# Factor split before the first norm, a norm read from SBUF, four banks for the last sums, earlier expert loads and unpadded V

### What is the reference?

```python
z = layernorm(x)
qu, qv = z @ u.T * SCALE, z @ v.T * SCALE          # 16 heads of 64 channels
p = sigmoid(einsum("bcsr,bctr->bcst", qu, qv))
g = (einsum("bcst,bctr->bcsr", p, qv) @ u + einsum("bcst,bcsr->bctr", p, qu) @ v) * SCALE
x1 = x + g
y = layernorm(x1)
dense = ffn(y + rmsnorm(causal_attention(y @ wq, y @ wk, y @ wv) @ wo))   # 16 heads of 16
sparse = rmsnorm(top2_of_8_experts(y, softmax(y @ router)))
out = x1 + dense + sparse
```

### What was edited?

Six things change:

- `stage_factors` runs before the first `stage_layernorm`. The loads of u, v and of the first batch's rows are issued at its start, and the wait for its stores is moved to the end of the norm. Its records stay allocated through the norm.
- The last batch's `total` is allocated outside `stage_pairs`, and the second norm reads it there. The store of that part of x1 remains; its wait is moved to the norm's end.
- The last turn's four sums (`g_job`) go to four PSUM banks: `misc` and three of `f_ps`.
- The 18 loads of expert weights are issued in the second norm instead of in the qkv stage, ahead of the norm's own stores.
- V is stored as 16 values for each head instead of 16 values and 16 ones.
- Attention fills the ones by a memset of its four windows, and loads V with four DMAs per turn, one for each head.

```diff
-def stage_layernorm(nc, name, src, zh, zl, z_keep, z_rows, ident, early, first, ntok):
+def stage_layernorm(nc, name, zh, zl, z_keep, z_rows, ident, loaded, early, late, first, ntok):
...
-        rows = sb("rows", [P, tiles, D])
+        rows, rows_in = loaded
...
-            for c in range(PARTS):
-                if c >= 2:
-                    sp.wait_ge(vars_done, c - 1)
-                sp.dma_start(rows[:, c * per:(c + 1) * per, :],
-                             src_t[:, c * per:(c + 1) * per, :]).then_inc(rows_in[c % 2], 16)
             start_early(sp, early)
             if z_keep is not None:
...
                 sp.wait_ge(z_kept, 16 * PARTS)
 
+            for done, count in late:
+                sp.wait_ge(done, count)
...
-                dve.wait_ge(rows_in[c % 2], 16 * (c // 2 + 1))
+                if rows_in is not None:
+                    dve.wait_ge(rows_in, 16)
...
@@ stage_factors
+            start_early(sp, early)
             for c in range(pairs):
                 sp.wait_ge(nat_low, c + 1)
                 sp.wait_ge(turned_low, c + 1)
                 sp.dma_start(packed[c], rec[:, c, :, :].rearrange("p r d -> p (r d)").bitcast(F32)).then_inc(stored, 16)
-            sp.wait_ge(stored, 16 * pairs)
...
@@ stage_pairs
+        def sum_of(turn, g):
+
+            return misc[:, :] if turn + 1 < TURNS or g == 0 else f_ps[:, g - 1, 0, :]
...
-            pool.wait_ge(x1_out, 16 * batches)
...
-                misc_free(("G", turn, g))
+                if turn + 1 < TURNS or g == 0:
+                    misc_free(("G", turn, g))
+                ps = sum_of(turn, g)
...
-                nc.vector.tensor_tensor(part, misc[:, :].rearrange("p (j d) -> p j d", j=2), part,
+                nc.vector.tensor_tensor(part, sum_of(turn, g).rearrange("p (j d) -> p j d", j=2), part,
                                         ALU.add).then_inc(misc_read, 1)
...
@@ stage_qkv
-        v_rows = [sb(f"v_rows{i}", [P, 4, HEADS, 2 * HD], F32) for i in range(2)]
+        v_rows = [sb(f"v_rows{i}", [P, 4, HEADS, HD], F32) for i in range(2)]
...
             sp.sem_inc(stored, 16)
-            start_early(sp, early)
...
-            for i in range(2):
-                nc.gpsimd.memset(v_rows[i][:, :, :, HD:], 1.0).then_inc(ones_set, 1)
...
@@ stage_attention
-                sp.dma_start(v_win[slot][:, :, :], v_src.rearrange("(t p) n -> p t n", p=P)).then_inc(v_in[slot], 16)
+
+                for h in range(4):
+                    sp.dma_start(v_win[slot][:, :, 2 * HD * h:2 * HD * h + HD],
+                                 v_src[:, HD * h:HD * (h + 1)].rearrange("(t p) n -> p t n", p=P)).then_inc(v_in[slot], 16)
...
             for slot in range(2):
-                sp.wait_ge(set_up[slot], 2)
+                sp.wait_ge(set_up[slot], 3)
                 load(slot, slot)
...
+            for i in range(2):
+                nc.gpsimd.memset(v_win[i][:, :, :], 1.0).then_inc(set_up[i], 1)
             nc.gpsimd.memset(mask[:, :], 0.0).then_inc(mask_set, 1)
...
+                nc.gpsimd.memset(v_win[i][:, :, :], 1.0).then_inc(set_up[i], 1)
...
@@ seq_preln
+            early += [(rows[:, :, :], x[0:seq, :].rearrange("(t p) d -> p t d", p=P), rows_in)]
+            used, stored = stage_factors(nc, inner, early, nat, factors_in, ident, packed, pairs)
+            spent += used + [factors_in, rows_in]
+            spent += stage_layernorm(nc, "ln1", zh, zl, None, None, ident, (rows, rows_in), [], [stored], 0, seq)
...
+                early += [(expert_raw[:, e, i, :, :], w, expert_in[e]) for e in range(EARLY_EXPERTS)
+                          for i, w in enumerate(expert_sources(sources, e))]
+                stage_layernorm(nc, "ln2", zh, zl, y_rows[done:, :], y_kept[:, done // P:, :], ident, (total, None), early,
+                                [x1_stored], done, seq)
```

More of the change, by code:

```diff
@@ L76, in stage_layernorm @@
         turned = ctx.enter_context(nc.psum_tensor(name + "_turned", [P, BANKS, CHUNK], F32))
-        rows_in = [sem(f"rows_in{i}") for i in range(2)]
         stats_done, vars_done = sem("stats_done"), sem("vars_done")
@@ L82, in stage_layernorm @@
         block = ctx.enter_context(nc.Block())
-        src_t = src.rearrange("(t p) d -> p t d", p=P)
         @block.sync
         def _(sp):
-            for c in range(PARTS):
-                if c >= 2:
-                    sp.wait_ge(vars_done, c - 1)
-                sp.dma_start(rows[:, c * per:(c + 1) * per, :],
-                             src_t[:, c * per:(c + 1) * per, :]).then_inc(rows_in[c % 2], 16)
             start_early(sp, early)
@@ L188, in stage_layernorm, with stage_factors @@
     return spent
-def stage_factors(nc, nat, factors_in, ident, packed, pairs):
+def stage_factors(nc, held, early, nat, factors_in, ident, packed, pairs):
+    rec = held.enter_context(nc.sbuf_tensor("factor_records", [P, pairs, 8, D], F32R))
     with ExitStack() as ctx:
-        rec = ctx.enter_context(nc.sbuf_tensor("factor_records", [P, pairs, 8, D], F32R))
         turned = ctx.enter_context(nc.psum_tensor("factor_turned", [P, 2, CHUNK], F32))
@@ L244, in _, with stage_pairs @@
                                         rec[:, c, 0:3:2, :].bitcast(F32), ALU.subtract).then_inc(turned_low, 1)
-    return spent
-def stage_pairs(nc, x, x1, y_rows, zh, zl, packed, ident, spent, routing, cleared, batches, seq, pairs):
+    return spent, (stored, 16 * pairs)
+def stage_pairs(nc, x, x1, y_rows, total, zh, zl, packed, ident, spent, routing, cleared, batches, seq, pairs):
     SCALE = 0.03125
@@ L310, in stage_pairs @@
         msg_low = sb("msg_low", [P, 2, seq], F32R)
-        total = sb("total", [P, BLK, D], F32)
         zeros = sb("zeros", [P, D], F32)
@@ L489, in g_job @@
                         for lhs, rhs in ((msg_high, f), (msg_high, f + 1), (msg_low, f)):
-                            last = nc.tensor.matmul(misc[:, j * D:(j + 1) * D], lhs[:, kind, tok],
+                            last = nc.tensor.matmul(ps[:, j * D:(j + 1) * D], lhs[:, kind, tok],
                                                     w[slot][:, rhs, :], start=(n == 0), stop=(n == 5))
@@ L696, in _ @@
                 add_g(TURNS - 1, g)
-    return own
+    return own, (x1_out, 16 * batches)
 HEADS = 16
@@ L702, with stage_qkv @@
 BIG = -1.0e37
-def stage_qkv(nc, held, zh, zl, raw, w_in, early, routing, ready, z_rows, scattered, qk_high, qk_low, v_aug, ident, ntok):
+def stage_qkv(nc, held, zh, zl, raw, w_in, routing, ready, z_rows, scattered, qk_high, qk_low, v_tok, ident, ntok):
     CH = ntok // CHUNK
@@ L725, in stage_qkv @@
         v_t = sb("v_t", [P, 2, CHUNK], F32)
-        v_rows = [sb(f"v_rows{i}", [P, 4, HEADS, 2 * HD], F32) for i in range(2)]
+        v_rows = [sb(f"v_rows{i}", [P, 4, HEADS, HD], F32) for i in range(2)]
         ps = ctx.enter_context(nc.psum_tensor("qkv_ps", [P, 6, CHUNK], F32))
         v_ps = ctx.enter_context(nc.psum_tensor("qkv_v_ps", [P, 2, CHUNK], F32))
-        w_rounded, w_split, ones_set = sem("w_rounded"), sem("w_split"), sem("ones_set")
+        w_rounded, w_split = sem("w_rounded"), sem("w_split")
         proj_ready, high_ready, low_ready = sem("proj_ready"), sem("high_ready"), sem("low_ready")
@@ L747, in _ @@
                     sp.wait_ge(v_ready, 1 + c * 2 + 2)
-                    sp.dma_start(v_aug.rearrange("(t p) n -> p t n", p=P)[:, bass.ds(c * 4, 4), :],
+                    sp.dma_start(v_tok.rearrange("(t p) n -> p t n", p=P)[:, bass.ds(c * 4, 4), :],
                                  v_rows[par][:, :, :, :].rearrange("p t h e -> p t (h e)")).then_inc(stored, 16)
@@ L815, in _ @@
                                         ALU.subtract).then_inc(w_split, 1)
-            dve.wait_ge(ones_set, 2)
             with dve.Fori(0, CH // 2, 1) as half:
@@ L828, in _ @@
                         dve.wait_ge(turned, 1 + c * 2 + ct + 1)
-                        nc.vector.tensor_copy(v_rows[par][:, :, ct * 8:ct * 8 + 8, 0:HD],
+                        nc.vector.tensor_copy(v_rows[par][:, :, ct * 8:ct * 8 + 8, :],
                                               v_ps[:, ct, :].rearrange("p (t h e) -> p t h e", t=4, h=8)
@@ L832, in stage_qkv, with stage_attention @@
     return stored, 16 + 48 * CH
-def stage_attention(nc, qk_high, qk_low, v_aug, o_raw, ident, waited, batches, seq):
+def stage_attention(nc, qk_high, qk_low, v_tok, o_raw, ident, waited, batches, seq):
     HQ = HEADS // 4
@@ L895, in rows @@
                         return d[base + hq * 64:base + hq * 64 + 64, b * seq:(b + 1) * seq]
-                    v_src = v_aug[b * seq:(b + 1) * seq, hq * P:(hq + 1) * P]
+                    v_src = v_tok[b * seq:(b + 1) * seq, hq * 64:(hq + 1) * 64]
                 else:
@@ L900, in rows @@
                         return d[bass.ds(hq * 64 + base, 64), bass.ds(b * seq, seq)]
-                    v_src = v_aug[bass.ds(b * seq, seq), bass.ds(hq * P, P)]
+                    v_src = v_tok[bass.ds(b * seq, seq), bass.ds(hq * 64, 64)]
```

(34 more changed lines are left out.)

### Where does the old version spend its time?

One profiled execution on the slowest core, in us unless ns is written; L12 is line 12 of the kernel. 1 busy time (PEld: TensorE's weight loads), 2 busy tenths in 40 slices (PEclk: granted clock), 3 DMA queues, 4 the chain that ended last, 5 costly groups with the idle time before them and its releaser, 6 DMA issues. The chain is left out here.

```text
span 3663.8 us, 54251 instructions
## 1 busy us (share of the span) xinstructions
PE 3411.0 (93%) x19977; PEld 2049.4 (56%) x19977; DVE 1381.3 (38%) x3243; ACT 1727.4 (47%) x2456; POOL 322.4 (9%) x410
## 2 busy tenths in 40 slices
PE   5999999999999999999999999378979999988997
PEld 3555555555555555555555555257845555557886
DVE  3222221222221122222122221425468778776565
ACT  3454444454444454445444544225526556554433
POOL 0010000000100000100000100150011111112211
PEclk9999999999999999999999999688969999999998
DMA  7000000100000100000100000494344334432212
GB/s 264 12 29 12 18 18 12 41 30 24 29 18 12 41 29 24 24 18 18 35 18 29 24 18 1 135 329 133 104 90 71 61 58 70 71 102 80 69 59 79
DMA packets 141117, 211.47 MB, mean 58 GB/s; under 512 B 12736, under 2 KB 105824, under 8 KB 139872
## 3 DMA queue, kind: packets, MB, share of 16 engines
q1 hardware_dynamic: 132576, 183.17, 18.2%
q0 software_dynamic: 8320, 25.17, 2.1%
HBM read 130.42 MB, written 77.59 MB: 57 GB/s over the span
## 5 line engine op out<-in xcount | busy, mean ns | idle before, releaser
L585 ACT ACTIVATE probs<-f_ps 128x1024 f32<-128x1024 f32 x1024 | 979.3, 1025 | 1103.0 <-PE f_ps L462 1103.0
L474 PE MATMUL acc<-probs,nat 128*64 128x512 f32 x4096 | 963.3, 602 | 0.0
L474 PEld LDWEIGHTS acc<-probs,nat 128*64 128x64 f32 x4096 | 259.8, 136 | 497.9 <-issue 386.6
L462 PE MATMUL f_ps<-uv_high 64*128 64x512 f32 x2048 | 443.5, 429 | 0.0
L1058 ACT ACTIVATE att_probs<-att_st 128x1024 f32<-128x1024 f32 (+3 forms) x388 | 297.5, 812 | 268.6 <-PE att_st L987 268.3
L462 PE MATMUL f_ps<-uv_low,uv_high 64*128 64x512 f32 x2048 | 403.7, 390 | 0.0
L462 PE MATMUL f_ps<-uv_high,uv_low 64*128 64x512 f32 x2048 | 401.4, 388 | 0.0
L970 PE MATMUL att_s<-att_k_stack,att_q_stack 96*128 96x512 f32 x836 | 300.6, 409 | 42.1 <-DMA att_q_stack<-qk_low 21.5
L1093 DVE CUSTOM_DVE_ANT_0 att_unused<-att_s,att_mask 128x128 bf16<-128x128 f32 (+3 forms) x554 | 254.8, 485 | 92.7 <-PE att_s L970 88.9
L637 DVE TENSOR_TENSOR total<-misc,total 128x512 f32<-128x512 f32 x128 | 88.6, 692 | 516.4 <-PE misc L490 516.4
L616 DVE TENSOR_SCALAR proj<-misc 128x512 f32<-128x512 f32 x128 | 88.6, 692 | 486.8 <-PE misc L502 486.8
(11 more groups left out here) (233 smaller groups left out, 4367.2 us busy)
## 6 DMA issues: line engine op xcount, KB each, us to landing
w<-packed_factors SPq DMA_DIRECT2D x64, 512.0 KB, 3.8
sorted_rows<-zeros SPq DMA_DIRECT2D x72, 128.0 KB, 2.1
moe_rows<-sorted_rows SPq DMA_DIRECT2D x72, 128.0 KB, 2.0
sorted_out<-moe_res SPq DMA_DIRECT2D x72, 128.0 KB, 1.7
att_k_stack<-qk_high SPq DMA_DIRECT2D x36, 256.0 KB, 6.7
att_q_stack<-qk_high SPq DMA_DIRECT2D x72, 128.0 KB, 5.8
att_v_win<-v_aug SPq DMA_DIRECT2D x18, 512.0 KB, 9.4
packed_factors<-factor_records SPq DMA_DIRECT2D x8, 1024.0 KB, 8.9
```

The costliest lines, as they stand in the source:

```text
L462: last = nc.tensor.matmul(f_ps[:, RUN_OF[s][1], h, :], mine[part, kind, part_rows], other[part, 1 - kind, cols], start=(n == 0), stop=(n = ...
L474: last = nc.tensor.matmul(acc[h * R:(h + 1) * R, :], nat[par][:, kind, blk, h * R:(h + 1) * R], probs[:, n % 2, i, h, :], start=(blk == 0) ...
L585: nc.scalar.activation(probs[:, n % 2, i, :, :], f_ps[:, i, :, :], ACT.Sigmoid).then_inc(probs_ready, 1)
```

### What were the times without the change?

| what | value |
|---|---|
| median of 3 runs | 3664.54 us |
| the profiled execution, its own time | 3665.61 us |
| its span | 3663.8 us |
| busy PE / ACT / DVE / POOL | 3411.0 / 1727.4 / 1381.3 / 322.4 us |
| hardware DMA queue | 132576 packets, 183.17 MB, 18.2% of 16 engines |
| slice 2381 to 2473 us (of 40 equal slices) | PE busy 7 tenths, DMA 9 tenths |
| V loads of attention (att_v_win) | 18 issues of 512 KB, 9.4 us to land |
| loads of six experts' weights | 18 issues, on the queue 2364.95 to 2376.72 us |

### Did it help?

The edit hardly moved the run time (-0.37%).

The changed kernel takes 3651.74 us (median of 7 runs, 3646.91 to 3656.98), the kernel before 3664.54 us (7 runs, 3662.96 to 3668.71): 12.8 us less, ratio 0.9963 (95% interval 0.9951 to 0.9974). The profiled execution took 3650.17 us, with a span of 3648.4 us.

A forecast was written before the change was run, and what follows sets the result against it. The kernel was taken as one chain of stages with barriers, each change acting at its own stage: -5.5 + 1 - 17 + 3 = -18.5 us, so 3646 us, range 3624 to 3662.

The forecast's parts named there:

- Four banks: End of the pairs: four PSUM banks for the last sums take away three waits of PE for VectorE, about 3 us.
- the end of the pairs: From the pairs' last sums to the router: gains eaten by stores queued behind expert weights, router at about 2325, plus 1 us.
- The head: Kernel start: factors first, their stores landing under the first norm, pairs starting near 39.5 us, minus 5.5 us.
- The norm from SBUF: Second norm: reading the last rows from SBUF, without waiting for x1's store and reload, saves about 7.5 us.
- The expert loads in the norm: Second norm: 4.7 MB of expert weights queued ahead of its stores; 10.7 MB take 33 us, router at about 2325.
- The qkv stage: Bytes set its pace; losing 4.7 MB of expert loads and 4.2 MB of padding is 27 us, taken as minus 17.
- Attention: V loads in 64 B pieces hide in steady state; at the start the first maxima queue behind two loads, plus 3 us.
- The way to 3694 us: Attention, strongest opposite case: small pieces at 80 ns a packet, 20 us a turn, maxima 3 us late 16 times.

### Why was the prediction right in direction and size, and wrong in three of its terms?

The forecast was 3646 us (3624 to 3662); 3651.74 was measured, faster as forecast. The kernel became 12.8 us faster because two changes brought more than a third one took back. The eight stores of factor records land under the first norm: with the wait for them put back alone, the kernel took 3663.67 us, 11.9 more than the changed one. V goes to memory without its padding: padded again alone, 3663.95 us, 12.2 more. Against them stand the expert loads moved into the second norm: moved back to the qkv stage alone, 3637.93 us, 13.8 less. Four banks and the norm from SBUF give 3.1 us each by the profile. (These numbers need not sum to 12.8: each edit was made alone to the changed kernel, and with the wait put back the pairs start 4.8 us later than before the change.)

That the total lay only 5.7 us from the forecast is in part luck. The forecast sum was 18.5 us less, the profiled executions show 15.4 less; the qkv stage gave 7.5 us less than forecast and the end of the pairs 1.9 less, and against that attention came out 4.6 us better, the head 1.5 better and the start of the pairs, which was not forecast, 3.1 better. The stages of which the forecast said nothing came out 2.7 us longer.

- **The head, forecast 5.5 us less.** With the factor work ahead of the norm, the stores were to land while the norm runs. Held, a little small. The factor loads were in at 10.7 us (forecast 11.5), the last store landed at 35.6, the norm's last instruction ended at 37.8 (38.5), the pairs' loads went out at 38.10 (39.5): 7.0 us less. With the wait for the stores put back, VectorE stood 13.0 us between factor work and norm. The Trainium skill, "DMA: Bandwidth & Descriptors", section "Rules for kernel authors", says to issue a DMA early, compute, and wait on its semaphore late; by that rule the stores' landing should vanish under the norm's 15 us, and the trace agrees.
- **The start of the pairs, not forecast.** TensorE's first matmul of the messages came 35.7 us behind the first load before, and 32.7 after. Before, the 512-column matmuls were 0.43 us apart from 52.4 to 78.3 us, which is the 1.2 GHz level; after, 0.43 apart from 45.0 to 52.4 and from 64.0 to 69.2, and 0.23 apart, the 2.4 GHz level, from 52.45 to 56.7 between them. (The granted-clock column reads 1.00 in the first of these stretches; the level is read from the matmuls.) It is not shown that the change brought this. Two other kernels with the same head, and with the same 9 us of idle TensorE before its first matmul, stayed 0.43 apart up to about 70 us and took 35.4 and 34.9 us, like the kernel before; two more went over early and took 31.2. Why the engine reached the higher level earlier in some was not tried.
- **Four banks, forecast 3 us.** Held: from the last msg_low, VectorE's last instruction ahead of the four sums, to the start of the last sum 9.90 us before, 6.80 after. VectorE's wait for each sum fell from 1.78 to 0.75 us.
- **The norm from SBUF, forecast 7.5 us.** The step "norming from SBUF about 7.5 more" failed: 3.1 us came, the load of the rows. The landing of the last store of x1 stayed on the path although the explicit wait for it was moved on, since the hand-over to the next stage holds until the DMA that GpSimd issued has landed. With the same store issued by SyncE, statistics began 1.65 us after the last sum began instead of 6.75, and the kernel took 3647.34 us.
- **The expert loads in the norm, forecast "the gain there is eaten, plus 1 us".** The mechanism, stores that land behind the loads queued ahead of them, was right, and its size too small: from the last msg_low to the router 42.7 us before, 45.7 after, 2.9 more. The forecast counted bytes, and this count fits: from 2296 to 2312 us the queue moved 348 to 350 GB/s without a pause. But SyncE holds the norm's stores back as well: it needs 20.46 us to issue the 18 loads, so the stores are issued 8 us after the norm's last instruction and land a median 6.0 us later. Which of the two would have held alone is not separated in the changed kernel. With the loads behind the stores the kernel took 3643.94 us, and there the router waited for SyncE's 12.06 us of issuing, not for bytes. The Trainium skill, "DMA: Bandwidth & Descriptors", section "Queues, rings and completion order", says that on each DMA engine descriptors are consumed in ring order. No run here shows that apart from the order of issue.
- **The qkv stage, forecast 17 us less.** The forecast let bytes alone set the pace, and took off 4.7 MB of expert loads and 4.2 MB of padding. This term was mis-sized; 9.5 us came. The step that failed is "it loses 4.7 MB of expert loads": those bytes cost nearly nothing there, since in the stage's first 15 us no q, k or v is stored yet. From 2374 to 2400 us of the kernel before, 399 GB/s moved while TensorE was busy for all 26 us:

```profile
2374.00:2400.00 26.00, 26.00 (x128) 21.60 (x126) 7.92 (x12) 7.18 (x12) 19.91 (x21) 1.00 1.06 399
```

  With the loads put back there alone, the stage took 99.4 us instead of 98.6. What paces the stage is narrower than its bytes: ScalarE waits, three times, until the stores of the round before have landed. The padding is 1.05 MB in each of four rounds, an estimated 3.3 us at the 317 GB/s of 2400 to 2424 us, and the three waits fell by 9.3 us together.
- **Attention, forecast 3 us more.** Did not come: 1.6 us less. The way to 3694 us that the forecast named assumed 80 ns for each piece of 64 B. In 400 us of attention the hardware queue moved (packets, MB, share of 16 engines), before and after:

```profile
q1 hardware_dynamic: 20591, 26.33, 39.4%
```

```profile
q1 hardware_dynamic: 60702, 22.81, 41.3%
```

  That is 43.5 ns a packet in the mean (0.413 x 16 x 400 / 60702), all behind compute: TensorE's one long wait for a DMA in the stage, for q at its start, took 21.5 us before and 22.1 after, and none for V is listed. The Trainium skill, "DMA: Bandwidth & Descriptors", section "Specifications", puts the least transfer for line rate at 512 B; pieces of 64 B do take more engine time per byte here, 22.81 MB in 41.3% against 26.33 MB in 39.4%, and it changed no wait that counts.

### What carries over to other kernels?

A load asked for earlier is free only if nothing that a barrier waits for stands behind it: ask where the queue is idle, and count the issuing engine's time (0.67 us each here, and 7.4 for one straight behind a 3 MB load) as well as the bytes. Price saved bytes at the waits that they shorten, not over a whole stage whose average looks full. A wait that is taken out of the code is gone only when the next stage starts sooner in the trace.

### What did the runs show of the hardware that was not expected?

- The hand-over between stages, as this program is built, waited for the DMA that GpSimd issued, without a wait in the code: the next stage began 5.7 us after a 1 MB store was issued, and its landing took 5.1. The same store from SyncE's queue is not waited for: the next stage began 0.9 us after its issue, and it landed 4.8 us after it.
- Issuing 18 loads of 256 KB took SyncE 12.06 us behind the norm's stores, and 20.46 us straight behind a 3 MB load. The difference is mostly one instruction: the first issue behind the 3 MB load took 7.42 us, the other 17 some 0.76 each. When a store of the norm was the first behind it, that store's issue took the time (5.28 us, and 7.58 before the change). Why the issue stands there was not tried.
- In the qkv stage before the change, the last of the 18 loads, the scatter and the first stores together ran at 399 GB/s from 2374 to 2400 us, and the later stores with the scatter at 315 to 317 (2400 to 2448 us).
- TensorE's start differed between executions of the same work: at the start of the pairs the 512-column matmuls stayed 0.43 us apart for some 25 us in four of the seven kernels, and in the other three went over to 0.23 apart for a while after 4 to 8 us. The start of the pairs took 31.2 to 35.9 us by that; the 2200.7 us behind it were equal within 0.03 us in all seven.
